# Graph attention: a head's mixing in three parts over three slots, and the output bias added by VectorE

## The diff under test

The mixing of a unit, 16 steps, is cut at 6, 12 and 16 and done in the first three slots, where it was two halves in the first two. The projection stays in the fourth slot. ScalarE's copies out of `mixed` move from the third slot to the fourth, in four pieces in place of two, the first bank of both heads first. The bias, which was a matmul of ones with a padded bias ahead of each projection, is a VectorE addition from PSUM to `z`; the Relu, which ScalarE made on the way out of PSUM, is a GpSimd operation on `z`. GpSimd's addition of the odd heads moves from the third slot of a unit to the first slot of the next, and the load of v two slots later. The core of the diff:

```diff
-    CHUNKS = 2
-    CW = PAIRED // CHUNKS
+    CUTS = (0, 6, 12, 16)
+    CHUNKS = len(CUTS) - 1
+    PIECES = 4
...
-                u, e = (t + 2) // T, (t + 2) % T
+                u, e = t // T, t % T
...
-                until(pool, halves_kept, b, 2 * UNITS, 4 * (g + 1))
+                until(pool, halves_kept, b, PIECES * UNITS, 2 * PIECES * (g + 1))
...
             def add_x(b, o):
                 zo = z[:, o % Z_RING, :]
+                until(pool, biased, b, QT, o + 1)
+                pool.nop(nofuse=True)
+                nc.gpsimd.tensor_scalar(zo, zo, 0.0, 0.0, ALU.max, ALU.add).then_inc(clipped, 1)
...
-                if t % (2 * T) == 2 and there(b, g, PAIRS):
+                if t % (2 * T) == T and there(b, g, PAIRS):
...
-                for j in range(c * CW, (c + 1) * CW):
+                    until(pe, halves_kept, b, PIECES * UNITS, PIECES * u)
+                for j in range(CUTS[c], CUTS[c + 1]):
...
-                until(pe, halves_kept, b, 2 * UNITS, 2 * (out_slot(o) // T if b is not LAST else min(out_slot(o) // T, UNITS)))
+                u = out_slot(o) // T - 1
+                until(pe, halves_kept, b, PIECES * UNITS, PIECES * u + 2 if there(b, u, UNITS) else PIECES * UNITS)
                 parts, w = (att_hi, att_lo), (wo_hi, wo_lo)
-                nc.tensor.matmul(outp, ones[:, :], bias_pad[:, :], start=True, stop=False)
                 terms = [(a, c, g) for a, c in TERMS for g in range(PAIRS)]
                 for n, (a, c, g) in enumerate(terms):
                     last = nc.tensor.matmul(outp, parts[a][:, g, :], w[c][:, g, :],
-                                            start=False, stop=n == len(terms) - 1)
+                                            start=n == 0, stop=n == len(terms) - 1)
                 last.then_inc(projected, 1)
...
-                            until(pe, clipped, b, QT, o + 1)
+                            until(pe, biased, b, QT, o + 1)
...
-            def keep_halves(b, par, u):
-                if b is FIRST and u == 0:
-                    act.wait_ge(wo_lo_done, 2)
-                until(act, part_mixed, b, UNITS * CHUNKS, (u + 1) * CHUNKS)
-                if u % UNITS == 0:
-                    until(act, att_lo_done, b, QT, (u // UNITS - 1) * QT)
-                if u % 2 == 0:
+            def keep(b, par, u, odd, first):
+
+                if odd == 0 and first:
+                    if b is FIRST and u == 0:
+                        act.wait_ge(wo_lo_done, 1)
+                    until(act, part_mixed, b, UNITS * CHUNKS, (u + 1) * CHUNKS)
+                    if u % UNITS == 0:
+                        until(act, att_lo_done, b, QT, (u // UNITS - 1) * QT)
+                if odd == 1 and first and u % 2 == 0:
                     until(act, att_kept, b, PAIRS, u // 2)
-                nc.scalar.activation(att_part(par ^ (u // UNITS & 1), u % HEADS), mixed_part(0), ACT.Copy
-                                     ).then_inc(halves_kept, 1)
-                nc.scalar.activation(odd_part(u % HEADS), mixed_part(1), ACT.Copy).then_inc(halves_kept, 1)
+                i = slice(0, 1) if first else slice(1, KB)
+                to = odd_part(u % HEADS) if odd else att_part(par ^ (u // UNITS & 1), u % HEADS)
+                nc.scalar.activation(to[:, i], mixed_part(odd, i), ACT.Copy).then_inc(halves_kept, 1)
...
-            def clip(b, o):
-                until(act, projected, b, QT, o + 1)
-                until(act, z_free[o % Z_RING], b, QT // Z_RING * 16, (o // Z_RING + 1) * 16)
-                nc.scalar.activation(z[:, o % Z_RING, :], outp, ACT.Relu).then_inc(clipped, 1)
...
-                if t % T == 2 and there(b, u, UNITS):
-                    keep_halves(b, par, u)
-                for o in outs_of(b, t, 1):
-                    clip(b, o)
+                keeping = t % T == CHUNKS and there(b, u, UNITS)
+                if keeping:
+                    keep(b, par, u, 0, True)
+                    keep(b, par, u, 1, True)
                 if there(b, t + 1, STEPS):
                     exponential(b, t + 1, 1)
                 for o in outs_of(b, t, -2):
                     split_high(b, par, o)
+                if keeping:
+                    keep(b, par, u, 0, False)
                 if there(b, t + 1, STEPS):
                     normalise(b, t + 1)
+                if keeping:
+                    keep(b, par, u, 1, False)
...
+            def add_bias(b, o):
+                until(dve, projected, b, QT, o + 1)
+                until(dve, z_free[o % Z_RING], b, QT // Z_RING * 16, (o // Z_RING + 1) * 16)
+                dve.nop(nofuse=True)
+                nc.vector.tensor_tensor(z[:, o % Z_RING, :], outp, bias[:, :], ALU.add).then_inc(biased, 1)
...
                 for e in range(2):
                     if t >= 0 and there(b, t, STEPS):
                         turn(b, t, e)
+                    for o in outs_of(b, t, 1):
+                        if e == 0:
+                            add_bias(b, o)
```

More of the change, by code:

```diff
@@ L370, in attend @@
         wo_lo = sb("wo_lo", [P, PAIRS, D], F32R)
-        bias_pad = sb("bias_pad", [P, D], F32R)
-        ones = sb("ones", [P, P], F32R)
+        bias = sb("bias", [P, D], F32)
         q_part = sb("q_part", [P, 2, 2, T * P], F32R)
@@ L396, in attend @@
         wo_raw = att[:, 0, 0:2, :].rearrange("p a (g n) -> p (a g) n", g=2)
-        bias_raw = att[:, 0, 2, 0:D]
         adj_first = prob_t[:, 1, :, :, :, :].rearrange("p j e t r -> p (j e t r)").bitcast(I32)
@@ L428, in attend @@
         projected = sem("projected")
+        biased = sem("biased")
         clipped = sem("clipped")
@@ L448, in odd_part, with mixed_part @@
             return att_odd[h % 2 * HD:(h % 2 + 1) * HD, :].rearrange("p (t i r) -> p i t r", t=QT, i=KB)
-        def mixed_part(odd):
-            return mixed[odd * HD:(odd + 1) * HD, :, 0:QT * BLK].rearrange("p i (t r) -> p i t r", t=QT)
+        def mixed_part(odd, i):
+            return mixed[odd * HD:(odd + 1) * HD, i, 0:QT * BLK].rearrange("p i (t r) -> p i t r", t=QT)
         def att_tile(par, o):
@@ L501, in _ @@
                     sp.dma_start(wo_raw, wo.rearrange("(g p) n -> p g n", p=P)).then_inc(wo_in, 16)
-                    sp.dma_start(bias_raw, bo.rearrange("(a n) -> a n", a=1).to_broadcast([P, D])).then_inc(bias_in, 16)
+                    sp.dma_start(bias[:, :], bo.rearrange("(a n) -> a n", a=1).to_broadcast([P, D])).then_inc(bias_in, 16)
                 sp.wait_ge(first_in, (t + 1) * 32)
@@ L527, in _ @@
         def _(pool):
-            nc.gpsimd.memset(bias_pad[:, :].bitcast(F32), 0.0).then_inc(consts, 1)
-            nc.gpsimd.memset(ones[:, :].bitcast(F32), 1.0).then_inc(consts, 1)
             nc.gpsimd.memset(half_power[:, :], -0.5).then_inc(consts, 1)
@@ L589, in finish @@
                                         ).then_inc(finished, 1)
-            pool.wait_ge(consts, 4)
+            pool.wait_ge(consts, 2)
             def slot(b, par, t):
@@ L633, in mix @@
                     until(pe, turned, b, TILES, (u + 1) * 2 * T)
-                    until(pe, halves_kept, b, 2 * UNITS, 2 * u)
-                for j in range(c * CW, (c + 1) * CW):
+                    until(pe, halves_kept, b, PIECES * UNITS, PIECES * u)
+                for j in range(CUTS[c], CUTS[c + 1]):
                     for i in range(KB):
@@ L647, in project_out @@
                 if b is FIRST and o == 0:
-                    pe.wait_ge(wo_lo_done, 2)
+                    pe.wait_ge(wo_lo_done, 1)
                 until(pe, att_lo_done, b, QT, o + 1)
-                until(pe, halves_kept, b, 2 * UNITS, 2 * (out_slot(o) // T if b is not LAST else min(out_slot(o) // T, UNITS)))
+                u = out_slot(o) // T - 1
+                until(pe, halves_kept, b, PIECES * UNITS, PIECES * u + 2 if there(b, u, UNITS) else PIECES * UNITS)
                 parts, w = (att_hi, att_lo), (wo_hi, wo_lo)
-                nc.tensor.matmul(outp, ones[:, :], bias_pad[:, :], start=True, stop=False)
                 terms = [(a, c, g) for a, c in TERMS for g in range(PAIRS)]
@@ L669, in slot @@
                     if b is LAST and o > -QT:
-                        until(pe, clipped, b, QT, o)
+                        until(pe, biased, b, QT, o)
                     project_out(b, o)
@@ L703, in split_high @@
                 nc.scalar.activation(att_hi[:, :, :], att_tile(par, o), ACT.Copy).then_inc(att_hi_done, 1)
-            def clip(b, o):
-                until(act, projected, b, QT, o + 1)
-                until(act, z_free[o % Z_RING], b, QT // Z_RING * 16, (o // Z_RING + 1) * 16)
-                nc.scalar.activation(z[:, o % Z_RING, :], outp, ACT.Relu).then_inc(clipped, 1)
             act.wait_ge(wo_in, 16)
-            act.wait_ge(bias_in, 16)
-            act.wait_ge(consts, 4)
             nc.scalar.activation(wo_hi[:, :, :], wo_raw, ACT.Copy).then_inc(wo_hi_done, 1)
-            for p in (0, BLK):
```

(7 more changed lines are left out.)

## The program it belongs to

```python
q = (x @ Wq + bq).reshape(16, 1024, 8, 64)      # k and v alike
logits = einsum('bqhd,bkhd->bhqk', q, k) / sqrt(64)
logits = where((adj > 0)[:, None], logits, -1e9)
attn = softmax(logits, axis=-1)
out = einsum('bhqk,bkhd->bqhd', attn, v).reshape(16, 1024, 512)
x = layernorm(x + relu(out @ Wo + bo), eps=1e-5)
```

## The kernel as it stood

| what | before |
|---|---|
| time, median of 3 (lowest to highest) | 4088.99 us (4085.67 to 4091.46) |
| profiled execution: time, span | 4092.45 us, 4090.7 us |
| busy share of the span: TensorE, VectorE, ScalarE, GpSimd | 86%, 70%, 59%, 46% |
| mean granted clock of TensorE | 0.911 |
| transposes of the 128 units, first to last start | 1125.4 to 4001.9 us |
| one slot's two masked maxima and two transposes | 2606.87 to 2611.54 us |
| one projection's bias matmul (median) | 793 ns |
| one mixing half beside its slot's scores | 3.71 us and 1.65 us |

### Profiler output for the unedited kernel

How to read it: one execution, slowest core, us unless ns; L and a number is a source line. 1 busy time by engine, 2 the same in 40 slices (tenths; PEclk the granted TensorE clock), 3 DMA queues, 4 the chain that set the end, 5 groups by cost and what they waited for, 6 DMA issues and landing times.

```text
span 4090.7 us, 115459 instructions
## 1 busy us (share of the span) xinstructions
PE 3519.6 (86%) x45184; PEld 2617.1 (64%) x45184; DVE 2854.2 (70%) x3757; ACT 2411.9 (59%) x3368; POOL 1880.8 (46%) x2104
## 2 busy tenths in 40 slices
PE   8999999999757888888887888888788888888885
PEld 6888888888645556665665666566566656666654
DVE  3333333333278898888888888788788888889991
ACT  2222222222166777776777777677677777777782
POOL 0000000000034666666666666666666666667665
PEclk9999999999878998888888888888888888889898
DMA  6565656565575776766676767676667666777661
GB/s 209 185 192 184 200 175 200 175 200 176 174 160 130 171 174 161 175 163 158 162 173 147 177 161 171 149 176 163 158 164 175 161 161 161 174 167 170 156 142 54
DMA packets 367025, 683.33 MB, mean 167 GB/s; under 512 B 167552, under 2 KB 167552, under 8 KB 333696
## 3 DMA queue, kind: packets, MB, share of 16 engines
q1 hardware_dynamic: 366464, 675.95, 65.0%
HBM read 474.48 MB, written 201.33 MB: 165 GB/s over the span
## 4 chain that ended last, share of the span: by engine, by line
PE 33%; issue 16%; DVE 12%; POOL 9%; ACT 2%; DMA 1%; DVEq 0%; POOLq 0%; SPq 0%; ACTq 0%
PE score L624 14%; PE mixed L640 10%; PE mixed L655 8%; DVE prob L755 5%; DVE prob_t L765 5%; POOL row_inv L546 2%; PE mixed L652 2%; DVE stats L772 1%; POOL prob L554 1%; POOL z L573 1%; ACT prob L680 1%; POOL att L561 1%; POOL att_lo L565 1%; POOL mask L539 1%; DMA prob_t<-in_adj_dram 1%
## 5 line engine op out<-in xcount | busy, mean ns | idle before, releaser
L624 PE MATMUL score<-k_part,q_part 64*128 64x512 f32 x6144 | 997.1, 464 | 511.2 <-DVE neg_max L755 488.9
L755 DVE CUSTOM_DVE_ANT_0 prob<-score,mask 128x1024 f32<-128x1024 f32 x1024 | 1210.8, 1220 | 258.1 <-PE score L624 195.9
L765 DVE STREAM_TRANSPOSE prob_t<-prob 128x1024 f32<-128x1024 f32 x1024 | 1212.7, 1223 | 130.1 <-POOL prob L554 129.9
L680 ACT ACTIVATE prob<-prob,neg_max 128x1024 f32<-128x1024 f32 x1024 | 1165.9, 1139 | 81.2 <-DVE neg_max L755 79.6
L624 PEld LDWEIGHTS score<-k_part,q_part 64*128 64x128 f32 x6144 | 625.1, 214 | 829.0 <-DVE neg_max L755 557.0
L640 PE MATMUL mixed<-prob_t,v_block 32*64 32x256 f32 x32768 | 961.6, 381 | 2.5 <-DVE prob_t L765 2.5
L686 ACT ACTIVATE prob<-prob,row_inv 128x1024 f32<-128x1024 f32 x512 | 590.6, 1154 | 503.0 <-POOL row_inv L546 503.0
L640 PEld LDWEIGHTS mixed<-prob_t,v_block 32*64 32x64 f32 x32768 | 736.5, 133 | 208.1 <-issue 104.7
L546 POOL TENSOR_TENSOR row_inv<-row_sum,neg_one 128x2 f32<-128x2 f32 x512 | 360.4, 704 | 891.7 <-ACT prob L680 891.7
L224 ACT ACTIVATE out_qk<-bank,bias_qk 128x512 fp32r<-128x512 f32 x256 | 176.2, 689 | 807.8 <-PE bank L184 794.7
L554 POOL TENSOR_SCALAR prob<-prob,row_inv 128x1024 f32<-128x1024 f32 x512 | 577.1, 1127 | 90.2 <-POOL row_inv L546 90.2
(11 more groups left out here) (47 smaller groups left out, 3250.9 us busy)
## 6 DMA issues: line engine op xcount, KB each, us to landing
qk_all<-out_qk SPq DMA_DIRECT2D x256, 512.0 KB, 2.8
k_part<-qk_all SPq DMA_DIRECT2D x256, 512.0 KB, 7.9
v_block<-v_all SPq DMA_DIRECT2D x512, 256.0 KB, 6.8
q_part<-qk_all SPq DMA_DIRECT2D x256, 256.0 KB, 6.1
adj_in<-in_adj_dram SPq DMA_DIRECT2D x120, 512.0 KB, 6.8
x_raw<-in_x_t_dram SPq DMA_DIRECT2D x32, 1024.0 KB, 7.2
v_all<-out_v SPq DMA_DIRECT2D x512, 64.0 KB, 1.7
x_res<-in_x_dram SPq DMA_DIRECT2D x128, 256.0 KB, 7.4
```

The costliest lines, as they stand in the source:

```text
L624: last = nc.tensor.matmul(score[e][:, cols], q_part[rows, u % 2, a, s * P:(s + 1) * P], k_part[rows, u % 2, c, cols], start=n == 0, stop=n ...
L680: nc.scalar.activation(part, part, ACT.Exp, bias=neg_max[:, t % RING, e:e + 1], scale=-1.0, accum_out=row_sum[:, t % RING, e:e + 1]).then_ ...
L755: nc.vector.tensor_tensor_reduce(out=prob[:, t % RING, e, :], in0=score[e][:, :], in1=mask[:, par ^ (t // STEPS), t % T + T * e, :], scale ...
L765: nc.vector.transpose(prob_t[:, u % 2, :, e, t % T, :], prob[:, t % RING, e, :].rearrange("p (j c) -> p j c", j=FJ)).then_inc(turned, 1)
```

## Measured

Run time went up by 4.2%.

The changed kernel takes 4264.56 us (median of 4 runs, 4260.13 to 4268.72), the kernel before in the same comparison 4090.22 us (4085.67 to 4097.95). The ratio is 1.0424, with a 95% interval of 1.0405 to 1.0444: 174 us slower.

What follows compares the result with a forecast made beforehand. VectorE sets the pace: a floor of about 20.3 us a unit, 2.4 us waiting for GpSimd and 0.4 us issue gaps make 23.1 us, 0.6 more, 128 times, some 77 us. Forecast 4165 us, range 4040 to 4255.

Steps and rivals of the forecast that it cites:

- the full slot: GpSimd's first slot of a unit: 3.47 us from residual addition to next inversion, no slack, so added work becomes VectorE's wait.
- the odd heads' addition: GpSimd, first slot of every second unit: 2.39 us enters beside the Relu; VectorE waits about 3.6 us there, 1.2 otherwise.
- the Relu sized by a like operation: GpSimd's first slot of a unit: the Relu moved there takes 0.77 us, by the like operation.
- the wait for GpSimd: VectorE, each unit: waits about 1.2 us in one unit and 3.6 us in the next, 2.4 us on average.
- two waits put at nothing: VectorE's waits: mixing in thirds ends those for scores, 2.8 plus 1.6 us fitting into 4.67; none counted for bias addition.
- the tail: Eight projections at the end: each loses its bias matmul but waits for an addition and Relu in series; within 5 us.
- The other side that the forecast named: GpSimd catches up in lighter TensorE slots: waits under 1 us, 21.7 us a unit, about 3990 us; faster given 0.25.

## Afterwards

### Why the prediction was right in its way and wrong in its size

**The main cause, outright.** The change is slower because it gives GpSimd a Relu of 1.95 us in a slot that was already full, and VectorE, which sets the pace, then waits for GpSimd's normalised tile: 329.5 us in all, where it waited 129.9. With the Relu on ScalarE instead, all else as changed, the kernel took 4048.55 us in place of 4264.56. The kernel before with that Relu alone moved to GpSimd took 4314.71 us, in one run, in place of 4082.63. With an operation of 0.62 us put in the Relu's place, which leaves the Relu out, the changed kernel took 4111.02 us, so the 1.33 us by which the Relu is longer are worth 153.5 of the 174 us lost.

**Right: the full slot.** The forecast read from the timeline that GpSimd's extra work in a unit's first slot, 3.47 us, let VectorE's transposes start without slack, and that what is added there becomes VectorE's wait. So it was: behind that slot, where the kernel before had next to no wait, the transposes wait 3.95 us on the mean of the units with the odd heads' addition and 1.25 us without. The direction was right for the reason given.

**Wrong: the Relu sized by a like operation.** The step that failed is the forecast's "0.77 us by the like operation" for the Relu on GpSimd. That was the layer norm's last step, an addition and a multiplication on the same 128x512 tile, 0.77 us in the trace. A maximum with zero is not like it: it took 1.951 us on the median of 128, and a second form of it, (max, max), 1.953. These 1.3 us between the Relu and the quick operation are worth 153.5 us, more than the whole distance of 100 us between the forecast, 4165 us, and the result.

The Trainium skill, GPSIMD Engine Reference, section 4.1 (Engine selection), says that one-input operations on GpSimd run at roughly line rate, in a row that names the maximum beside addition and multiplication. This case agrees for addition with multiplication (0.62 and 0.77 us, where VectorE's pass over the same tile for the moments took 0.66) and disagrees for the maximum (1.95 us); the measurement decides.

**Near by luck: the wait for GpSimd.** The forecast's sum for a unit was 20.3 us of VectorE's own time (19.5 and 0.7, which make 20.2), 2.4 us of waits for GpSimd and 0.4 us of issue gaps, 23.1 us. Measured were 20.0 us without the waits, 2.57 us and 0.02 us. The term for GpSimd came out nearly right with a Relu 2.5 times as long as forecast, because a second error hid the first. With the operation of 0.62 us the wait was 1.76 us a unit, 3.15 in the units with the odd heads' addition and 0.26 in those without, where the forecast had 3.6 and 1.2 with 0.77 us; how 1.2 us follow from 0.77 it did not work out. So the slot of the changed kernel had slack that was put at none, and the Relu's true length used it up.

**Wrong: two waits put at nothing.** Thirds of the mixing were to end the waits for scores; these fell from 195.9 to 97.2 us, 0.76 us a unit. And VectorE's bias addition waits 38.9 us, 0.30 us a unit, for the projection, which the forecast had not counted. With these two a unit comes to the measured 23.67 us. In part they follow from the Relu: with the quick operation in its place 81.1 and 23.3 us were left. With the Relu on ScalarE and the odd heads' addition one slot later the scores' share was 43.9 us. In the timeline one wait that is left, 0.95 us, follows on 6.40 us in which TensorE idled and a making of the scores in 2.93 us, at a granted clock of 0.50, in place of 1.66. Over the units the mean granted clock was 0.87, and 0.89 before.

**Wrong: the tail.** It was to stay within 5 us and grew by 20.6 us (88.8 to 109.4). There the operations on one projection stand in series, and the Relu enters with 1.94 us, the bias addition with 0.69 us; what left were the Relu on ScalarE, 0.60 us, and the bias matmul, 0.47 to 0.77 us.

**Right: the odd heads' addition is the second cost.** With the Relu off GpSimd, moving that addition one slot later took the kernel from 4048.55 to 3958.46 us. With the Relu still there the same move gave 53 us only. The other side that the forecast named, 21.7 us a unit, came about only with both out of the slot: 21.32 us a unit.

**Open.** Mixing in three parts and the bias on VectorE were not run apart; together, with GpSimd relieved, they stand in a kernel at 0.9681 of the time before. Why the maximum is slow on GpSimd no run here shows.

### What to carry to other kernels

Before work is moved to an engine that is 46% busy (64% within its stage, 1833.4 of 2878 us), look at the slot in which it lands: here the slot, not the share, was full, and of the 1.33 us by which the Relu was longer than a quick operation some 1.2 us a unit came out in the kernel's time. Size a moved operation by a row of the same engine and the same operation; where the profile has none, say that the term is unmeasured and widen the range. When several moves come in one change, undo them one at a time: here the change became a gain of 3% once one of its moves was undone and another shifted by a slot.

### What the hardware showed that was not expected

On GpSimd, one operation on 128x512 floats in place took 0.62 us with (add, mult) by constants, 0.77 us with (add, mult) by values from a tile, and 1.95 us with (max, add) or (max, max). The mask's (min, max) from 32-bit integers to bytes took 1.04 us for twice the elements, so it is not every maximum that is slow. Nor is it that VectorE works beside it: in the tail, with VectorE idle, the Relu took 1.94 us.

The Trainium skill, Perfetto Trace Analysis, section GPSIMD Engine Instruction, warns that GpSimd's spans are unreliable and that start-to-start spacing should be used. Here the two agree: from the Relu's start to the next start 2.14 us passed (2616.83 to 2618.97), of which the row gives 1.96 to the Relu and 0.17 to the wait behind it.
